# ScalarE's functions of an image sorted by table set, the second half of z moved ahead of theta

**Profiler page.** How to read it: one execution, slowest core, us unless ns; L and a number is a source line. 1 busy time by engine, 2 the same in 40 slices (tenths; PEclk the granted TensorE clock), 3 DMA queues, 4 the chain that set the end, 5 groups by cost and what they waited for, 6 DMA issues and landing times. The chain is left out here.

```text
span 1327.2 us, 29603 instructions
## 1 busy us (share of the span) xinstructions
PE 1194.0 (90%) x10142; PEld 1016.0 (77%) x10143; DVE 797.3 (60%) x1510; ACT 683.4 (51%) x1240; POOL 530.5 (40%) x531
## 2 busy tenths in 40 slices
PE   1698898898988898888868999999999999999997
PEld 1477777787777776777656888888888888888886
DVE  5577788877778887778745764333333433433331
ACT  2455555656545655555526675444444444444441
POOL 0333444433434433344410776144444444444420
PEclk9888898988888998899978999999999999999998
DMA  5111122221022220121112553122223333333324
GB/s 165 40 57 37 37 72 73 73 71 40 32 71 71 71 71 21 50 72 49 49 33 87 196 194 122 49 48 47 47 47 48 49 49 47 48 49 50 56 32 159
DMA packets 61988, 88.99 MB, mean 67 GB/s; under 512 B 8882, under 2 KB 52578, under 8 KB 61874
## 3 DMA queue, kind: packets, MB, share of 16 engines
q1 hardware_dynamic: 44290, 65.64, 15.4%
q0 software_dynamic: 17072, 20.61, 9.9%
q10 hardware_dynamic: 576, 2.09, 0.4%
HBM read 56.41 MB, written 26.88 MB: 63 GB/s over the span
## 5 line engine op out<-in xcount | busy, mean ns | idle before, releaser
L313 PE MATMUL bank<-scratch,ffn_lo 128*128 128x256 f16 x1008 | 276.7, 275 | 0.0
L1344 ACT ACTIVATE scratch<-bank 128x512 f32<-128x512 f32 x220 | 130.8, 594 | 263.7 <-PE bank L313 248.8
L1390 DVE SCALAR_TENSOR_TENSOR scratch<-scratch 128x512 f16<-128x512 f32 x220 | 152.7, 697 | 171.5 <-ACT scratch L1349 171.5
L311 PE MATMUL bank<-scratch,ffn_hi 128*128 128x256 f16 x880 | 241.8, 275 | 7.0 <-DVE scratch L1383 7.0
L311 PE MATMUL bank<-ffn_hi,scratch 128*128 (+1 forms) x880 | 240.9, 274 | 2.0 <-DVE scratch L1398 2.0
L312 PE MATMUL bank<-scratch,ffn_hi 128*128 128x256 f16 x880 | 241.7, 275 | 0.0
L312 PE MATMUL bank<-ffn_lo,scratch 128*128 (+1 forms) x880 | 240.8, 274 | 0.0
L313 PE MATMUL bank<-ffn_hi,scratch 128*128 (+1 forms) x880 | 240.8, 274 | 0.0
L1311 POOL DMA_INDIRECT h_sum<-scratch x78 | 125.9, 1614 | 206.8 <-DVE scratch L1405 194.9
L311 PE MATMUL bank<-scratch 128*128 128x256 f16 (+3 forms) x512 | 148.0, 301 | 27.1 <-PEq L174 23.8
L312 PE MATMUL bank<-scratch 128*128 128x256 f16 (+3 forms) x512 | 148.6, 300 | 0.0
(11 more groups left out here) (214 smaller groups left out, 2630.9 us busy)
## 6 DMA issues: line engine op xcount, KB each, us to landing
scratch<-in_x SPq DMA_DIRECT2D x16, 768.0 KB, 5.8
scratch<-in_w_ffn SPq DMA_DIRECT2D x16, 640.0 KB, 5.4
ffn_lo<-in_w_ffn SPq DMA_DIRECT2D x16, 512.0 KB, 5.0
h_sum<-ffn_lo SPq DMA_DIRECT2D x16, 256.0 KB, 4.2
x_rows<-ffn_lo SPq DMA_DIRECT2D x16, 256.0 KB, 4.4
scratch<-x_rows SPq DMA_DIRECT2D x16, 256.0 KB, 5.1
scratch<-h_sum SPq DMA_DIRECT2D x16, 256.0 KB, 2.8
ffn_hi<-scratch SPq DMA_DIRECT2D x8, 448.0 KB, 6.1
```

The lines of the kernel that those rows point to most:

```text
L311: pe.matmul(out, a[0], b[0], start=start, stop=False, skip_group_check=True)
L313: return pe.matmul(out, a[1], b[0], start=False, stop=stop, skip_group_check=True)
L1344: A(hs[n % 2], H[n][:, :], ACT.Silu, scale=inv1).then_inc(s_silu, 1)
L1390: STT(hT[r][1][:, c, :], hs[n % 2].rearrange("p (c t) -> p c t", c=2), S_FH, hT[r][0][:, c, :], ALU.mult, ALU.subtract).then_inc(s_hl, 1)
```

**Timings so far.**

- time, median of 3 runs: 1333.5 us (1323.84 to 1333.76)
- the profiled execution's time: 1328.94 us
- its span: 1327.2 us
- granted TensorE clock, mean: 0.941
- busy: TensorE, VectorE, ScalarE, GpSimd: 90%, 60%, 51%, 40%
- busy in 200 to 300 us: TensorE, VectorE, ScalarE, GpSimd: 93.00, 82.48, 56.07, 40.85 us
- table loads of ScalarE up to 560 us: 55, of 1283 ns each

**Reference program.**

```python
z, x, B, C, dd_dt, dd_A, trap, angles = jnp.split(proj, idx, axis=-1)
A = jnp.minimum(-jax.nn.softplus(dd_A), -A_FLOOR)
dt = jax.nn.softplus(dd_dt + dt_bias)
tr = jax.nn.sigmoid(trap)
theta = jnp.cumsum(jnp.tanh(angles)[:, :, None, :] * dt[..., None] * jnp.pi, axis=1)
# in the scan over rows, for every head:
alpha = jnp.exp(A_t * dt_t)
beta, gamma = (1.0 - tr_t) * dt_t * alpha, tr_t * dt_t
# B and C are turned by cos(theta), sin(theta); the state decays by alpha
out = y * jax.nn.silu(z_h)
```

**Change tried.** Tanh leaves `pb` and goes into a new piece `pq` behind `k3`, headed by a hand-written load of the set with tanh, silu and sine; a new piece `exp` behind `conv` loads the set with exponential and logarithm. `pb` keeps the exponential and VectorE's split of the log decay; what VectorE makes from the tanh goes to `pq`. The piece `pc` goes behind `cg`, and `z1` in front of `th`, on every engine.

```diff
+SET_EXP_LN, SET_SILU = "natural_log_exp_and_others", "silu_and_others"
...
         ORDER = ["k0", "turn", "dx", "h0", "ln2", "uT", "n2", "y0", "k1", "grey", "pa", "y1", "k2", "split", "pb",
-                 "px", "t3", "y2", "k3", "pc", "z0", "cg", "lg", "w", "y3", "xg", "xb", "th", "z1", "t1", "sin", "conv",
-                 "bt", "ln1", "xi", "u", "t2"]
+                 "px", "t3", "y2", "k3", "pq", "z0", "cg", "pc", "lg", "w", "y3", "xg", "xb", "z1", "th", "t1", "sin", "conv",
+                 "exp", "bt", "ln1", "xi", "u", "t2"]
...
         (ScalarE)
             def pb(b, p):
+                act.wait_ge(s_pd, b + 1)
+                wait(act, s_bet, b)
+                A(m["dec1"], m["pd"], ACT.Exp, scale=-1.0).then_inc(s_al, 1)
+
+            def pq(b, p):
+                act.preload_act_table_set(SET_SILU)
+                A(m["tan"], m["mi"][:, :, 3 * NH:NM], ACT.Tanh).then_inc(s_ta, 1)
                 A(m["ttr"], m["mi"][:, :, 2 * NH:3 * NH], ACT.Tanh, scale=0.5).then_inc(s_tt, 1)
-                A(m["tan"], m["mi"][:, :, 3 * NH:NM], ACT.Tanh).then_inc(s_ta, 1)
-                act.wait_ge(s_pd, b + 1)
-                A(m["dec1"], m["pd"], ACT.Exp, scale=-1.0).then_inc(s_al, 1)
+
+            def exp(b, p):
+                act.preload_act_table_set(SET_EXP_LN)
...
         (VectorE)
             def pb(b, p):
+                nw(s_pd, b)
+                wait(dve, s_cb, 4 * (b - 1))
+                TS(m["pc"][p][0], m["pd"], S_Q, None, ALU.mult).then_inc(s_ph, 1)
+                nw(s_ph, b)
+                STT(m["pc"][p][1], m["pd"], S_Q, m["pc"][p][0], ALU.mult, ALU.subtract).then_inc(s_pl, 1)
+
+            def pq(b, p):
                 dt = m["sp"][:, :, 0:NH]
                 nw(s_ta, b)
...
                 last.then_inc(s_q, 1)
-                nw(s_pd, b)
-                wait(dve, s_cb, 4 * (b - 1))
-                TS(m["pc"][p][0], m["pd"], S_Q, None, ALU.mult).then_inc(s_ph, 1)
-                nw(s_ph, b)
-                STT(m["pc"][p][1], m["pd"], S_Q, m["pc"][p][0], ALU.mult, ALU.subtract).then_inc(s_pl, 1)
                 nw(s_tt, b)
                 TS(m["tr"], m["ttr"], 0.5, 0.5, ALU.mult, ALU.add).then_inc(s_tr, 1)
```

More of the change, by code:

```diff
@@ L565, in t3 @@
                 A(m["xnT"], R1[:, :].rearrange("p (k t) -> p k t", k=KC), ACT.Copy).then_inc(s_ntc, 1)
-            program(act, dict(grey=grey, split=split, conv=conv, h0=h0, uT=uT, w=w, pa=pa, pb=pb, pc=pc, px=px, cg=cg, z0=z(0),
-                              z1=z(1), sin=sin, t1=t1, t3=t3,
+            program(act, dict(grey=grey, split=split, conv=conv, h0=h0, uT=uT, w=w, pa=pa, pb=pb, pq=pq, pc=pc, px=px, cg=cg, z0=z(0),
+                              z1=z(1), sin=sin, exp=exp, t1=t1, t3=t3,
                               **{f"k{j}": pair(j) for j in range(4)}))
@@ L828, in _ @@
                 STT(lo, w32, S_W, hi, ALU.mult, ALU.subtract).then_inc(s_lo, 1)
-            program(dve, dict(grey=grey, split=split, ln1=ln1, u=u, uT=uT, w=w, pa=pa, pb=pb, pc=pc, cg=cg, th=th, bt=bt, xi=xi, t1=t1, t2=t2, ln2=ln2, n2=n2, lg=lg, y1=lambda b, p: half(b, p, 0),
+            program(dve, dict(grey=grey, split=split, ln1=ln1, u=u, uT=uT, w=w, pa=pa, pb=pb, pq=pq, pc=pc, cg=cg, th=th, bt=bt, xi=xi, t1=t1, t2=t2, ln2=ln2, n2=n2, lg=lg, y1=lambda b, p: half(b, p, 0),
                               y3=lambda b, p: half(b, p, 1), **{f"k{j}": pair(j) for j in range(4)}))
```

**Estimate beforehand.** TensorE was taken as the bound in the image loop. Saved loads gave near 0; moved VectorE work cost 1.5 to 1.9 us an image, 1.7 x 15 = 25 us, giving 1358 us, 8 times in 10 between 1336 and 1379.

**Effect.** New time over old: 1.0186, so slower.

| | before | after |
|---|---|---|
| time, median | 1333.63 us (1323.84 to 1333.79, 4 runs) | 1352.25 us (1349.13 to 1359.0, 4 runs) |
| ratio, 95% interval | | 1.0186 (1.0153 to 1.0219) |
| profiled execution: time, span | 1328.94, 1327.2 us | 1351.67, 1349.9 us |
| granted TensorE clock, mean | 0.941 | 0.942 |
| transposes of `turn` for the 3rd and the 15th image start at | 105.3, 584.2 us | 108.7, 601.2 us |

The change made the kernel slower by 1.9%. The last image reaches `turn` 22.6 us later and the span is 22.7 us longer, so all of it arose in the mixer and nothing was lost or won in the experts. Twelve images in steady order carry 12 x 1.14 = 13.7 us; the start carries 3.4 us and the last image the other 5.5 us (43.3 us against 37.7).

What follows compares the result with a forecast made beforehand.

Steps and rivals of the forecast that it cites:

- Slower, 1358 us, between 1336 and 1379.: Whole kernel: 1358 us, 8 times in 10 between 1336 and 1379 us; slower by over 1% at chance 0.66.
- 15 images of 1.7 us: Loop over images: fifteen images in steady order, each 1.7 us longer, make 25 us.
- The two loads saved are worth near 0.: ScalarE, in front of Ln and at the head of `k0`: removing two 1.28 us loads an image ends no TensorE wait.
- 1.5 us of small operations, 0.4 us of waiting for the tanh, up to 0.5 us for GpSimd, less 0.5 us of room: 1.5 to 1.9 us an image.: VectorE behind the fourth pair of heads: work moved into its gap-free stretch, 2.0 to 2.4 us later, less 0.5 us free.
- The term for GpSimd: VectorE behind the tanh: GpSimd's product with gamma, now beside other VectorE work, adds up to 0.5 us an image.
- The wait for the tanh: VectorE behind the fourth pair of heads: about 0.4 us an image waiting for the tanh behind its load.
- The waits at `turn` follow from the end of the convolution, which the change leaves alone.: TensorE at the transposes of `turn`: its only long waits, 32.1 us in 12 images, for normalised rows, left unchanged.
- TensorE will wait for the gating.: TensorE at the transposes of `t1`: they start at 249.89 us, gating ends at 249.32, so only about 0.5 us is free.
- The second half of z in front of theta fills TensorE while the turns are late.: TensorE in front of theta: z's second half fills the time but cannot bring the gating forward; no size given.
- A lower granted clock after the new holes could add some.: TensorE behind the new holes: a lower granted clock could add time to the 25 us; no size given.
- The strongest other side: VectorE's stretch has room, 1322 us.: VectorE's later stretch absorbs the lag, earlier exponentials shorten each image by 0.7 us: 1322 us; faster by over 1%, chance 0.14.

**Why the prediction was right in direction and size, and wrong in its path.**

The main cause: grouping the tanh with silu and sine moved VectorE's work behind the tanh from a place where VectorE idled to the start of its gap-free stretch, and that made two chains longer which meet at VectorE's rounding of theta. One is VectorE's own work up to the gating; the other goes from the tanh over the turns, their split and its copies on VectorE to theta on TensorE. From the products of the fourth pair of heads to the rounding VectorE took 8.39 us instead of 5.99; from the rounding to the rows that `turn` transposes it took 10.95 us instead of 11.96, which gave 1.0 us back. TensorE got 1.8 us of new waits an image (15.7 us in front of theta and 6.1 us in front of the transposes of `t1`, in 12 images). An image grew from 39.91 to 41.05 us and the kernel from 1333.6 to 1352.3 us, by 1.9%. The kernel with the new order and automatic loads took 1350.7 us, so the order did it and not the loads; with both chains made shorter (the FFN weights' split in front of the fourth pair of heads, the four small operations for the gates, gamma and beta behind the turns' split and the logits' copy) the changed kernel took 1328.2 us, against 1326.8 us for the kernel before measured beside it, ratio 0.9991 (0.9961 to 1.0021).

Point by point:

- *Slower, 1358 us, between 1336 and 1379.* Measured 1352.25 us. The direction and the size held: 25 us were forecast, 18.6 us came in the medians and 22.7 us in the profiled spans. Part of that is luck. The 25 us were 15 images of 1.7 us; measured were 1.14 us an image in steady order, and the last image alone lost 5.5 us, which no term foresaw.
- *The two loads saved are worth near 0.* Too low. The kernel before with one load saved, the other two placed out of the way and nothing moved took 1318.9 us against 1329.5, 0.8% faster. Half of it is a wait of TensorE at the head of the first pair of heads, 5.0 us in twelve images, that went. No load ended that wait: it ended about 0.3 us behind GpSimd's turning of C, which came late behind its product of x with beta, and with the loads elsewhere that product started 2.2 us behind the rounding of theta instead of 3.4. The prediction had read only TensorE's longest wait and took the small ones for nothing. The other half is not settled. In the new order, on the other hand, the loads are indeed worth nothing measurable (1350.7 us with four an image, 1352.3 us with two; each was compared with the kernel before, and the intervals of the two ratios overlap).
- *1.5 us of small operations, 0.4 us of waiting for the tanh, up to 0.5 us for GpSimd, less 0.5 us of room: 1.5 to 1.9 us an image.* Up to the gating the sum held: the new waits are 1.8 us an image, and the rounding came 2.4 us later behind the fourth pair, at the top of the 2.0 to 2.4 us forecast. The term for GpSimd had a wrong reason, that its product with gamma was now beside other VectorE work. It was so before, where it held up the turns' split and a copy; now it holds up beta's product (1.00 us instead of 0.17) and the split (1.51 us). What it costs grew by 0.8 us an image, not by up to 0.5. The wait for the tanh was 0.24 us and not 0.4.
- *The waits at `turn` follow from the end of the convolution, which the change leaves alone.* This step failed too, and here most of the gap between the 1.7 us forecast for an image and the 1.14 us measured arose. Before, VectorE waited 0.5 us in the mean for the convolution's results. After the change it waited for them no longer, and the way from the rounding of theta to the rows for `turn` was 1.0 us shorter. That the second half of z, which no longer stands between theta and the convolution, made this room fits the runs (with theta put back in front of it the way was 11.74 us, at a lower clock), but no run shows it apart.
- *TensorE will wait for the gating.* This step failed in its path. The gating ended 0.5 us late for TensorE, but 1.3 us of the wait lay in front of theta. With the FFN weights' split moved out of VectorE's stretch the gating was early, and the kernel took 1354.9 us, no less: the rounding of theta then waited for TensorE, and the gain came back as a longer wait at `turn` (38.4 instead of 32.4 us). With only the tanh chain made shorter, by the small operations for the gates, gamma and beta put behind the turns' split, it took 1345.9 us, with the same 41.0 us an image. Only both together brought 1.9%.
- *The second half of z in front of theta fills TensorE while the turns are late.* Right, but no price was put on it. With theta put back in front the kernel took 1383.6 us, 2.3% more than the changed kernel (1.0417 against 1.0186), although TensorE's idle time was nearly the same (64.5 us in twelve images against 62.9).
- *A lower granted clock after the new holes could add some.* Not in the steady images of the changed kernel: 0.942 against 0.941 over the whole run, and 1.00 in the ten microseconds around the two holes. In the last image it did: one hole of 2.7 us in front of theta, behind it 256-column matmuls of 0.42 us instead of 0.27 and a granted clock of 0.83 over ten microseconds. That image took 43.3 us instead of 37.7. With theta in front, one hole of 2.59 us took the place of two shorter ones, the clock in the ten microseconds from there was 0.66, and a 512-column matmul behind it took 0.63 us, the 1.2 GHz level, instead of 0.38.
- *The strongest other side: VectorE's stretch has room, 1322 us.* In front of the rounding of theta it had none beyond the 0.5 us that was counted; behind it the lag was in part absorbed, by 1.0 us an image, which this side had in sight and the forecast had not. The loads alone gave 0.8%.

The slowing of VectorE beside GpSimd fits what the Trainium skill says in "SBUF — State Buffer", section "SBUF: two separate sides": the two engines share a pair of ports, and whichever instruction takes it first keeps it for its whole length while the other is fully blocked, also for a VectorE operation with two inputs in SBUF. This case agrees: the operations that took 0.83 and 0.82 us more than by themselves are a product and a split, each with two SBUF inputs, beside two operations of GpSimd of about 1.0 us each, and the product grew by the same amount with 16 columns as the split with 512.

On the loads, "ScalarE: Activation LUTs", section "What ACT_TABLE_LOAD costs", of the Trainium skill has 1283 ns for the load and about 1380 ns more for a drain with every switch. The first number is the trace's. The second is not seen here: the exponential ended at 251.85 us, the load ran from 251.86 to 253.14 and the tanh started at 253.16, so a switch cost 1.28 us.

**What to carry to other kernels.**

Grouping functions by table set saves 1.28 us of ScalarE for each load, but it moves the consumers of these functions too: look where the other engines' work behind the moved function lands, and whether that stretch has idle time. Then follow the lag to the end of the loop: here 2.4 us arose and 1.0 us of it was absorbed further on. When two chains end at the same operation, a test that shortens one of them shows nothing; shorten each alone and both together before a cause is given up. Saving or moving a load with nothing else moved is the cheap part of such a change: here one load saved and two put elsewhere gave 0.8%. And look at the first and the last pass of a loop by themselves: a quarter of this loss lay in the last image.

**What the runs showed of the hardware.**

One hole of 2.6 us on TensorE cost more than two holes of 1.3 and 0.5 us with work between them. The first was measured in the changed kernel with theta put back in front of the second half of z, the second in the changed kernel itself. The idle time over 12 images was 64.5 against 62.9 us, but the granted clock from 100 to 600 us was 0.86 instead of 0.92, and an image took 2.1 us longer, 31 us in the whole kernel.

One product of GpSimd, two operations of together 2.04 us, made a 16-column product of VectorE take 1.00 us instead of 0.17. A move of VectorE's small operations has to be priced by what runs on GpSimd beside them, and not by their own length.
